# Which query blocks of causal attention are transposed by VectorE and DMA, and when the next pair's weights are split

## The edit

In windows 1 to 25 only query block 3 takes the way of VectorE and DMA; block 2 is transposed by TensorE and split from PSUM like blocks 0 and 1. BT and MV hold one block. Two of the four diagonal squares are copied by VectorE, two by ScalarE. The low part of the moved block is one GpSimd subtraction. The biases of all pairs are loaded once into `bias1`. The high part of the next pair's K weights is made after R0 of the window, and its low part between the two normalisations of that window, where both stood later. `stage` is refilled in four parts, each from SyncE as soon as its part is split, instead of one DMA from ScalarE's queue. The written orders change accordingly.

```diff
-        STEADY_PE = (steps("T0 T1 S0 O0 S1 Q0 S2 K1 S3 B0 V2"), steps("T0 T1 S0 Q0 S1 O0 S2 K1 S3 B0 V2"))
-        STEADY_ACT = (steps("W2 T0 T1 S0 C2 C3 S1 Q0 D0 D1 S2 D2 D3 K1 B0 S3"),
-                      steps("W2 T0 T1 S0 Q0 C2 C3 S1 D0 D1 S2 D2 D3 K1 B0 S3"))
-        STEADY_DVE = (steps("S0 W2 U3 T0 T1 O0 S1 Q0 S2 R0 K1 S3 B0 R1 U2"),
-                      steps("S0 W2 U3 T0 T1 S1 Q0 O0 S2 R0 K1 S3 B0 R1 U2"))
+        STEADY_PE = (steps("T0 T1 S0 O0 S1 T2 Q0 S2 K1 S3 B0 V2"),
+                     steps("T0 T1 S0 Q0 S1 T2 O0 S2 K1 S3 B0 V2"))
+        STEADY_ACT = (steps("T0 T1 S0 W2 C3 Q0 S1 T2 S2 K1 D0 D1 B0 S3"),
+                      steps("T0 T1 S0 W2 C3 Q0 S1 T2 S2 K1 D0 D1 B0 S3"))
+        STEADY_DVE = (steps("S0 T0 T1 U3 W2 S1 T2 Q0 S2 O0 R0 K1 D2 D3 S3 B0 R1"),
+                      steps("S0 T0 T1 U3 W2 S1 T2 Q0 S2 O0 R0 K1 D2 D3 S3 B0 R1"))
...
         def turns(w):
 
-            return CT * w - 2 * moved_windows(w)
+            return CT * w - moved_windows(w)
...
-            sp.dma_start(stage[:], pack1[0]).then_inc(ld_pack, 16)
...
+            def load_part(p, part):
+
+                cols = slice(part * W_COLS, (part + 1) * W_COLS)
+                sp.dma_start(stage[:, cols], pack1[p][:, cols]).then_inc(ld_pack[part], 16)
...
+                for i, j in SP_MOVES:
+                    sp.dma_start(MV[w % 2][j * QUAD:(j + 1) * QUAD, :, i * QUAD:(i + 1) * QUAD],
+                                 BT[w % 2][i * QUAD:(i + 1) * QUAD, :, j * QUAD:(j + 1) * QUAD]
+                                 ).then_inc(moved[w % 2], 16)
+                q = PAIR_OF[(w + 3) // 2] if loads_k(w) else PAIRS
+                if q < PAIRS - 1:
+                    sp.wait_ge(wa_dve, q + 1)
+                    load_part(q + 1, 0)
...
-                act.copy(PT_hi[w % 2][:, 0:c + 1, c * P:(c + 1) * P], MV[w % 2][:, 0:c + 1, c - 2, :]).then_inc(mv_hi, 1)
+                act.copy(PT_hi[w % 2][:, :, c * P:(c + 1) * P], MV[w % 2][:, :, :]).then_inc(mv_hi, 1)
...
-                for c in range(2, CT):
-                    pool.wait_ge(mv_hi, 2 * moved_windows(w) + c - 1)
-                    pool.tensor_tensor(PT_lo[w % 2][:, 0:c + 1, c * P:(c + 1) * P], MV[w % 2][:, 0:c + 1, c - 2, :],
-                                       PT_hi[w % 2][:, 0:c + 1, c * P:(c + 1) * P], ALU.subtract).then_inc(mv_lo, 1)
+                last = (slice(None), slice(None), slice(SEQ - P, SEQ))
+                pool.wait_ge(mv_hi, moved_windows(w + 1))
+                pool.tensor_tensor(PT_lo[w % 2][last], MV[w % 2][:, :, :], PT_hi[w % 2][last],
+                                   ALU.subtract).then_inc(mv_lo, 1)
...
                 normalise(w + 1, 0)
+                if loads_k(w):
+                    split_a(PAIR_OF[(w + 3) // 2], 1)
                 normalise(w + 1, 1)
                 if w == WINDOWS - 4:
                     rstd(6)
-                if loads_k(w):
-                    split_a(PAIR_OF[(w + 3) // 2], 1)
...
+            def turn_diagonal(w, i):
+
+                if i == 2:
+                    dve.wait_ge(bt_done, moved_windows(w + 1))
                     if w >= FIRST_MOVED + 2:
+                        dve.wait_ge(mv_lo, moved_windows(w - 1))
+                part = (slice(i * QUAD, (i + 1) * QUAD), slice(None), slice(i * QUAD, (i + 1) * QUAD))
+                dve.tensor_copy(MV[w % 2][part], BT[w % 2][part]).then_inc(mv_turned, 1)
...
                     elif kind == "R":
                         recip1(w + 1, c)
+                        if c == 0 and loads_k(w):
+                            load_a(PAIR_OF[(w + 3) // 2], 1)
+                    elif kind == "D":
+                        turn_diagonal(w, c)
                     elif kind == "U":
-                        turn_blocks(w + 1 if c == 2 else w, c)
-                        if c == 3 and loads_k(w - 1):
-                            load_a(PAIR_OF[(w + 2) // 2], 1)
+                        turn_blocks(w, c)
```

More of the change, by code:

```diff
@@ L39 @@
 QUAD = P // 4
+MOVED = CT
 MOVES = 16 * 12
@@ L49 @@
 W_COLS = KD * 2 * DH
-PACK = 4 * W_COLS + 6
+PACK = 4 * W_COLS
+BIASES = 6
 QMAX = 127.0
@@ L54, with build @@
 ROUND = 1.5 * 2.0 ** 23
-def build(nc, x, wq0, wk0, wv0, fcT, fcb, wupT, wgateT, wdownT, pack1, bo1, qw, qb, out):
+def build(nc, x, wq0, wk0, wv0, fcT, fcb, wupT, wgateT, wdownT, pack1, bias_all, bo1, qw, qb, out):
     ctx = ExitStack()
@@ L96, in build @@
         WO_lo0 = sb("WO_lo0", [P, 2, D], F32R)
-        bqk = [sb(f"bqk{i}", [P, 4]) for i in range(2)]
-        bv = [sb(f"bv{i}", [P, 2]) for i in range(2)]
+        bias1 = sb("bias1", [P, PAIRS, BIASES])
         qw_sb = sb("qw_sb", [P, KD, D])
@@ L135, in build @@
         memb = ExitStack()
-        BT = [sb(f"BT{i}", [P, CT, 2, P], F32, memb) for i in range(2)]
-        MV = [sb(f"MV{i}", [P, CT, 2, P], F32, memb) for i in range(2)]
+        BT = [sb(f"BT{i}", [P, MOVED, P], F32, memb) for i in range(2)]
+        MV = [sb(f"MV{i}", [P, MOVED, P], F32, memb) for i in range(2)]
         memb.close()
@@ L188, in build @@
         ld_w = [sem(f"ld_w{i}") for i in range(3)]
-        ld_pack = sem("ld_pack")
+        ld_pack = [sem(f"ld_pack{i}") for i in range(4)]
         st_out = sem("st_out")
@@ L212, in build @@
         wa_hi, wa_dve, wa_pool = sem("wa_hi"), sem("wa_dve"), sem("wa_pool")
-        wb_dve, wb_pool, bv_ready = sem("wb_dve"), sem("wb_pool"), sem("bv_ready")
+        wb_dve, wb_pool, bias_ready = sem("wb_dve"), sem("wb_pool"), sem("bias_ready")
+        ld_bias1 = sem("ld_bias1")
         pj_psum, pj_hi, pj_lo = sem("pj_psum"), sem("pj_hi"), sem("pj_lo")
@@ L216, in build @@
         t_psum, pt_hi, t_free = sem("t_psum"), sem("pt_hi"), sem("t_free")
-        bt_zero, bt_done = sem("bt_zero"), sem("bt_done")
+        bt_done = sem("bt_done")
         moved = [sem(f"moved{i}") for i in range(2)]
-        mv_diag, mv_hi, mv_lo = sem("mv_diag"), sem("mv_hi"), sem("mv_lo")
+        mv_diag, mv_turned, mv_hi, mv_lo = sem("mv_diag"), sem("mv_turned"), sem("mv_hi"), sem("mv_lo")
         z_psum, z_hi, z_free = sem("z_psum"), sem("z_hi"), sem("z_free")
@@ L253, in build @@
             0: steps("T0 T1 S0 T2 T3 S1 Q0 S2 K1 A0 S3 V2"),
-            1: steps("T0 T1 S0 S1 Q0 S2 K1 S3 V2"),
+            1: steps("T0 T1 S0 T2 S1 Q0 S2 K1 S3 V2"),
             WINDOWS - 6: steps("T0 T1 S0 O0 S1 T2 T3 Q0 S2 K1 B0 S3 V2 A0"),
@@ L262, in build @@
             0: EVEN_ACT,
-            1: steps("W2 T0 T1 S0 S1 Q0 D0 D1 S2 D2 D3 K1 S3"),
-            WINDOWS - 6: steps("W2 T0 T1 S0 C2 C3 S1 T2 Q0 S2 T3 K1 B0 S3 A0"),
+            1: steps("W2 S0 T0 T1 T2 S1 Q0 D0 S2 D1 K1 S3"),
+            WINDOWS - 6: steps("W2 T0 T1 S0 C3 S1 T2 Q0 S2 T3 K1 B0 S3 A0"),
             WINDOWS - 5: EVEN_ACT,
@@ L270, in build @@
         DVE_ORDER = {w: STEADY_DVE[w % 2] for w in range(2, LAST_MOVED)} | {
-            0: steps("T0 T1 S0 W2 T2 T3 S1 Q0 S2 R0 K1 S3 A0 R1 U2"),
-            1: steps("S0 W2 U3 T0 T1 S1 Q0 S2 R0 K1 S3 R1 U2"),
-            LAST_MOVED: steps("S0 W2 U3 T0 T1 S1 Q0 O0 S2 R0 K1 S3 B0 R1"),
+            0: steps("T0 T1 S0 W2 T2 T3 S1 Q0 S2 R0 K1 S3 A0 R1"),
+            1: steps("S0 U3 W2 T0 T1 T2 S1 Q0 D2 S2 R0 K1 D3 S3 R1"),
+            LAST_MOVED: steps("S0 T0 T1 U3 W2 S1 T2 Q0 S2 O0 R0 K1 D2 D3 S3 B0 R1"),
             WINDOWS - 6: steps("S0 W2 T0 T1 O0 S1 T2 Q0 S2 T3 R0 K1 B0 S3 R1 A0"),
@@ L304, in by_dma @@
             return FIRST_MOVED <= w <= LAST_MOVED
+        SP_MOVES = tuple((i, j) for j in range(CT) for i in range(CT) if i != j)
         def moved_windows(w):
@@ L327, in window_work @@
                 yield kind, c
-        def stage_refill(w):
-            return 1 if w == 0 else PAIR_OF[w // 2 + 1] + 1 if loads_v(w) and w < WINDOWS - 8 else 0
         LN_BANKS = {0: (0, 1), 1: (0, 1), 2: (0, 1), 3: (0, 1), 4: (0, 1), 5: (6, 7)}
@@ L392, in _ @@
                          wdownT.rearrange("(k p) d -> p k d", p=P)).then_inc(ld_w[2], 16)
-            sp.dma_start(stage[:], pack1[0]).then_inc(ld_pack, 16)
-            sp.wait_ge(bt_zero, 1)
+            def load_part(p, part):
+                cols = slice(part * W_COLS, (part + 1) * W_COLS)
+                sp.dma_start(stage[:, cols], pack1[p][:, cols]).then_inc(ld_pack[part], 16)
+            for part in range(4):
+                load_part(0, part)
+            sp.dma_start(bias1[:].rearrange("p a b -> p (a b)"), bias_all[:, :]).then_inc(ld_bias1, 16)
@@ L395, in _ @@
+            sp.wait_ge(wa_dve, 1)
+            load_part(1, 0)
+            sp.wait_ge(wa_pool, 2)
+            load_part(1, 1)
+            load_part(1, 2)
+            sp.wait_ge(wb_pool, 1)
+            load_part(1, 3)
             for w in range(FIRST_MOVED, LAST_MOVED + 1):
-                sp.wait_ge(bt_done, 2 * moved_windows(w + 1))
+                sp.wait_ge(bt_done, moved_windows(w + 1))
                 if w >= FIRST_MOVED + 2:
-                    sp.wait_ge(mv_lo, 2 * moved_windows(w - 1))
@@ L399, in _ @@
[L399 to L405, removed]
```

(95 more changed lines are left out.)

9 lines of the change are left out of this document (1 added, 8 removed).

## The computation

```python
x = x + L1_attn(layernorm(x), ...)          # x: 2 x 512 x 256

q = einsum('bpd,hde->bphe', x, W_Q) + b_Q   # 16 heads of 128
k = einsum('bpd,hde->bphe', x, W_K) + b_K
v = einsum('bpd,hde->bphe', x, W_V) + b_V
scores = einsum('bqhe,bkhe->bhqk', q, k) / sqrt(128)
scores = where(causal, scores, -1e5)
attn = softmax(scores, axis=-1)
z = einsum('bkhe,bhqk->bqhe', v, attn)
out = einsum('bqhe,hed->bqd', z, W_O) + b_O
```

## Where the time went without the edit

| | before |
|---|---|
| median of 3 runs | 539.41 us (539.05 to 539.8) |
| the profiled execution | 537.88 us |
| its span in the trace | 536.1 us |
| TensorE matmuls busy | 505.0 us (94%) |
| VectorE busy | 386.7 us (72%) |
| ScalarE busy | 329.8 us (62%) |
| GpSimd busy | 249.2 us (46%) |
| share of TensorE in the chain that ended last | 68% |
| GpSimd subtraction `PT_lo<-MV,PT_hi` (L1074) | 50 of 1188 ns |
| ScalarE copy `MV<-BT` (L884) | 100 of 400 ns |
| ScalarE `PT_hi<-MV` (L890) | 50 of 562 ns, 16.8 us idle before, for the DMA |
| DMAs `MV<-BT` | 300 of 32 KB, 2.0 us from issue to landing |

### One profiled run, no edit

The page is one execution under the profiler, slowest core; times in us unless marked ns, Lnnn a source line. Parts: engine busy times, 40 slices in busy tenths (PEclk is TensorE's granted clock), DMA queues, the critical chain, the costliest instruction groups (busy, mean ns, idle before and its releaser), DMA issues.

```text
span 536.1 us, 9477 instructions
## 1 busy us (share of the span) xinstructions
PE 505.0 (94%) x3127; PEld 443.3 (83%) x3127; DVE 386.7 (72%) x968; ACT 329.8 (62%) x788; POOL 249.2 (46%) x325
## 2 busy tenths in 40 slices
PE   8999999999999897999999999999999999999972
PEld 7888899998888785988888888888789778899861
DVE  2757776946554976877778678668858886667897
ACT  2446533563545566786876876867778668555552
POOL 2235142433645437456446546635744665422234
PEclk9999999999999999999999999999999999999995
DMA  8900000000000032422423422432432332100002
GB/s 285 349 5 1 1 0 1 1 1 1 2 0 1 0 90 45 113 38 42 115 37 46 113 41 41 113 47 33 111 48 36 91 63 33 17 0 1 2 0 78
DMA packets 89936, 27.38 MB, mean 51 GB/s; under 512 B 82080, under 2 KB 88352, under 8 KB 88864
## 3 DMA queue, kind: packets, MB, share of 16 engines
q1 hardware_dynamic: 87792, 18.37, 16.7%
q10 hardware_dynamic: 2096, 8.41, 4.6%
HBM read 15.88 MB, written 1.05 MB: 32 GB/s over the span
## 4 chain that ended last, share of the span: by engine, by line
PE 68%; DVE 18%; ACT 6%; issue 4%; DMA 2%; POOL 1%; SPq 0%; DVEq 0%; ACTq 0%
PE bank L367 17%; PE bank L368 16%; PE bank L369 16%; DVE SM L1399 3%; PE bank L558 3%; PE bank L620 3%; PE bank L559 3%; PE bank L622 3%; PE bank L621 3%; ACT PR L869 2%; PE bank L631 2%; DMA Wv_sb<-wv 2%; ACT K_hi L863 1%; PE bank L569 1%; DVE K_lo L1389 1%
## 5 line engine op out<-in xcount | busy, mean ns | idle before, releaser
L869 ACT ACTIVATE PR<-SM,nmax 128x128 f32<-128x128 f32 (+3 forms) x128 | 72.2, 564 | 73.0 <-DVE nmax L1399 69.6
L1074 POOL TENSOR_TENSOR PT_lo<-MV,PT_hi 128x384 fp32r<-128x384 f32 (+1 forms) x50 | 58.4, 1188 | 29.5 <-ACT PT_hi L890 29.5
L1399 DVE CUSTOM_DVE_ANT_0 SM<-bank,causal 128x128 f32<-128x128 f32 (+3 forms) x128 | 60.5, 474 | 2.4 <-PE bank L622 2.3
L367 PE MATMUL bank<-XT_hi,W_hi 128*128 128x512 f32 x128 | 51.9, 405 | 5.5 <-issue 3.1
L1019 POOL TENSOR_TENSOR E_lo<-E,E_hi 128x512 fp32r<-128x512 f32 x24 | 31.1, 1300 | 54.6 <-ACT E_hi L793 47.3
L369 PE MATMUL bank<-XT_hi,W_lo 128*128 128x512 f32 x128 | 50.4, 394 | 0.0
L368 PE MATMUL bank<-XT_lo,W_hi 128*128 128x512 f32 x128 | 50.4, 394 | 0.0
L1389 DVE SCALAR_TENSOR_TENSOR K_lo<-bank,bqk,K_hi 128x512 fp32r<-128x512 f32 x32 | 24.0, 750 | 36.3 <-ACT K_hi L863 36.3
L620 PE MATMUL bank<-K_hi,Q_hi 128*128 128x128 f32 (+3 forms) x128 | 43.2, 337 | 3.8 <-DVE K_lo L1389 3.8
L367 PE MATMUL bank<-PT_hi,V_hi 128*128 128x128 f32 (+3 forms) x130 | 41.7, 321 | 3.2 <-issue 2.4
L1065 POOL TENSOR_TENSOR PR<-PR,rec 128x128 f32<-128x128 f32 x32 | 12.9, 403 | 68.2 <-DVE rec L1406 68.2
(11 more groups left out here) (173 smaller groups left out, 1718.5 us busy)
## 6 DMA issues: line engine op xcount, KB each, us to landing
MV<-BT SPq DMA_DIRECT2D x300, 32.0 KB, 2.0
stage<-pack ACTq DMA_DIRECT2D x7, 1027.0 KB, 5.0
stage<-pack SPq DMA_DIRECT2D x1, 1027.0 KB, 16.6
X<-x SPq DMA_DIRECT2D x2, 512.0 KB, 8.8
wraw<-wupT SPq DMA_DIRECT2D x1, 1024.0 KB, 10.5
wraw<-wgateT SPq DMA_DIRECT2D x1, 1024.0 KB, 12.4
wraw<-wdownT SPq DMA_DIRECT2D x1, 1024.0 KB, 14.9
Wk_sb<-wk SPq DMA_DIRECT2D x3, 256.0 KB, 4.6
```

Of the source, the lines that this page charges most:

```text
L367: pe.matmul(dst, a_hi, b_hi, start=first, stop=False, skip_group_check=share)
L869: act.activation(PR[:, c, 0:(c + 1) * P], SM[:, c % 2, 0:(c + 1) * P], ACT.Exp, bias=nmax1[:, c:c + 1], scale=-1.0, accum_out=sum1[:, c:c ...
L1074: pool.tensor_tensor(PT_lo[w % 2][:, 0:c + 1, c * P:(c + 1) * P], MV[w % 2][:, 0:c + 1, c - 2, :], PT_hi[w % 2][:, 0:c + 1, c * P:(c + 1) ...
L1399: dve.tensor_tensor_reduce(SM[:, c % 2, 0:n], bank[2 + c % 2][:, 0:n], causal[:, SEQ - n:SEQ], 1.0, HIGHEST, ALU.add, ALU.min, nmax1[:, c: ...
```

## Forecast, written ahead of the run

The prediction took TensorE to bound windows 1 to 25. Added transposes of 7.4 us less 12 us of gaps and pipeline refilling gave -4.6 us, so about 534.8 us, with a range of 530 to 541 us.

## Measured

New time over old: 0.9975, so close to no change.

| | before | after |
|---|---|---|
| median of 20 runs each, same chip | 539.82 us (538.5 to 540.74) | 538.26 us (536.59 to 540.38) |
| ratio after / before | | 0.9975, 95% interval 0.9964 to 0.9986 |
| the profiled execution | 537.88 us | 537.96 us |
| its span in the trace | 536.1 us | 536.0 us |
| TensorE matmuls busy | 505.0 us | 509.2 us |

The change is faster by 0.25%, about 1.4 us, where 4.6 us had been forecast. The profiled execution of before is one of its faster runs (537.88 us, 1.9 us under its median, with a mean granted clock of 0.989 where 26 other runs of it had 0.983 to 0.989), and that of after took 537.96 us, so the two traces are level and the 1.4 us stand in neither of them.

The account below looks back on a forecast made before the run.

Parts of the forecast that it names:

- TensorE sets the pace: Windows 1 to 25: TensorE busy 48.88, 47.23 and 47.90 of three 50 us stretches, every other engine under 39 of 50.
- the transposes are cheap: On TensorE in windows 1 to 25: three added 128x128 transposes per window at 0.10 us each, 7.4 us in all.
- VectorE and ScalarE would trade about equal work: For the third query block in windows 1 to 25, the two engines exchange about equal work; no size given.
- the gaps go: On TensorE: 12 us back from gaps ahead of K projection, scores and PV product, and from pipeline refilling behind them.
- ScalarE and VectorE have slack: In windows 1 to 25 both have room for the traded work, being busy under 39 of 50 us.
- The part on the K weights: At changes of head pair, splitting K most of a window earlier removes nearly all waits at K projection and scores.
- The way to the slower side: DMAs land no sooner, ScalarE holds their queue, PV waits stay, 4 us of K waits return: about 543 us; slower 0.19.

## Looking back

### Why the direction was right and the gain a third of what was forecast

**The main cause.** The change takes away about 18 us of gaps on TensorE and puts two things in their place: three more transposes per window, 6 to 7.5 us over 25 windows, and a wait ahead of these transposes that sums to 11.5 us. The wait is for a PSUM bank: the third block is transposed into the bank that holds the first, and VectorE has not read that one yet. With these transposes put into another bank, and the product with V waiting for the read of that bank in addition, the kernel took 532.65 us beside 538.26 us for the change as made, and the gap ahead of them fell to under 0.1 us. That single wait cost about 5 us, more than the 3.2 us that the forecast missed by. Summed, 18 us of gaps against 6 to 7.5 us of work and 11.5 us of wait make nearly a draw, and the stretch of these windows took 261.98 us in the trace before and 261.92 us in the trace after; the 1.4 us by which the runs differ are in neither trace and stay unexplained.

**What was right: TensorE sets the pace, and the transposes are cheap.** The forecast charged 7.4 us for 75 transposes of 0.10 us. In the changed kernel three of them take 0.27 us from start to start, and 0.24 us in the kernel with the bank of their own. That VectorE and ScalarE would trade about equal work did not hold: over the kernel ScalarE's busy time fell by 27.8 us and VectorE's rose by 12.0 us.

**What was right, and undersized: the gaps go.** The forecast counted 12 us back. By the starts of the matmuls 18 us went: 6.55 us ahead of the Q and K projections, 5.88 us ahead of the first scores and 5.57 us ahead of the product with V. The forecast read idle times, and part of each gap stands in the pipeline's refilling behind it, for which it allowed too little. What closed the gap ahead of the product with V (one GpSimd subtraction fewer, half the bytes in the DMAs, the refill in parts) no run separates.

**That the direction held was luck.** Two errors nearly cancelled: the gaps gave 6 us more than was counted, and a wait that was not counted took 11.5 us. With the counted 12 us alone, the sum with this wait, 7.4 - 12 + 11.5, would have come out 6.9 us slower.

**The step that failed: the sum had no term for what the added work waits for.** It was 7.4 us for the transposes less 12 us of gaps, -4.6 us: the transposes were priced by how long they run, and the wait for their bank, 11.5 us, stood at nothing, on the ground that ScalarE and VectorE have slack. On average they have; but at the moment in question VectorE is late. Its timeline in the changed kernel shows it:

```profile
322.30 0.16 DVE L1416 RECIPROCAL rec<-sum 128x1 f32<-128x1 f32 x1 [0.22 <-ACT PR L896]
322.45 0.29 DVE L1409 CUSTOM_DVE_ANT_0 SM<-bank,causal 128x128 f32<-128x128 f32 x1
322.67 0.08 DVE L1409 DVE_READ_ACCUMULATOR2_ANT nmax<- 128x1 f32 x1
322.67 0.61 DVE L1420 TENSOR_TENSOR PT_lo<-bank,PT_hi 128x128 fp32r<-128x128 f32 x2
323.55 0.71 DVE L1429 STREAM_TRANSPOSE BT<-PR 128x512 f32<-128x512 f32 x1 [0.27 <-POOL PR L1083]
```

The reciprocal for the last query block (322.30) waits for ScalarE's exponential, and the maximum of the next window's first scores follows; only then, from 322.67, does VectorE read block 0. TensorE could have started block 2 at 322.75, 0.12 us after the start of the matmul ahead of it, and starts it at 323.10. Before the change nothing on TensorE asked for that bank again until the next window.

**Only about half of it came back.** With the bank freed, the stretch of windows 1 to 25 fell from 261.92 to 256.81 us, so 5.1 of 11.5 us came back, 2.0 of them in its first two windows (22.45 to 20.47 us), where the longest of these waits had stood. Most of the rest is found in other waits, 0.3 us in each of six windows for the low part of V and four single ones of 0.4 to 1.0 us, all but one for VectorE, so VectorE's order looks like the next limit. That was not tried: no run put VectorE's read of the first block earlier, which would be the other way to take the wait away. What remains of the difference is not accounted for piece by piece.

**The part on the K weights was wrong in its reason.** The forecast put much of the gain down to splitting the K weights sooner. In the changed kernel, with the split put back to where it is late, the time was 538.59 us beside 538.26 us, no difference that these runs resolve; once the bank was freed, the late split cost about 1.3 us (533.95 beside 532.65 us). On the kernel before, the sooner split alone gave about 2.5 us (ratio 0.9954, 95% interval 0.9923 to 0.9985), although it closed some 10 us of gaps, because the wait ahead of the product with V rose from 5.6 to 11.6 us. So a gap that was closed at one step of TensorE opened in part at the next step that was not ready.

Why the K gaps are gone in the changed kernel even with the late split is known for one of the two. The gap ahead of the projections was hidden by the wait for the bank: with the split late and the bank freed it stood at 6.0 us again, beside 2.7 us with the split sooner. The gap ahead of the first scores stayed closed in that kernel too, and its cause was not tried. The trace before has ScalarE copying two diagonal squares right ahead of K's high part, for which K's low part and the first scores then wait; in the new order K's high part stands ahead of these copies:

```profile
337.47 0.83 ACT L884 COPY MV<-BT 32x256 f32<-32x256 f32 x2
338.33 0.69 ACT L863 ACTIVATE K_hi<-bank,bqk 128x512 fp32r<-128x512 f32 x1
```

**The way to the slower side did not occur.** It was that the DMAs, still twelve per window, would land no sooner and the product with V would go on waiting. ScalarE's wait for them, 200 to 455 us, fell from 14.9 us in 12 times before to 1.2 us in 4 after:

```profile
ACT PT_hi L890 <- DMA MV<-BT: 14.9, 12, 2.0
```

```profile
ACT PT_hi L916 <- DMA MV<-BT: 1.2, 4, 0.4
```

SyncE issues these DMAs in both kernels; one takes as long to issue as before (0.60 us beside 0.61) and lands in 1.8 instead of 2.0 us with half the bytes. In the trial of the sooner K split on the kernel before, ScalarE once waited 3.66 us for the squares while a refill of 1 MB was in flight with them; in the changed kernel the refill comes in four parts of 256 KB behind the moves, and the moves are half as large. Which of the two prevents it there was not tried.

**The free columns of the shared bank.** The first block fills 128 of the bank's columns and the third 384, together the 512 columns that other matmuls of this kernel write into one bank, so both could be written side by side; no run tried it. The Trainium skill, "PSUM — Partial Sum Buffer", in the section "PSUM bank collisions raise a hardware error", says that two engines may not use one bank and quadrant at the same time even at different addresses. By that rule the free columns are no way out, and the wait is one for the bank as a whole. No run here shows a collision; what the runs show is that another bank removes the wait.

### What to carry to other kernels

When work is moved onto the engine that sets the pace, price it with its waits: for each added instruction, name the buffer it writes and look in the trace for when the last reader of that buffer is done, not only for how long the instruction runs. Judge a closed gap together with the next step in the engine's order: some 10 us closed at one place gave about 2.5 us at the end here. And read gaps on a pipelined engine from start to start; the idle column shows only part of them (0.19 of the 0.35 us between 322.75 and 323.10).

### What the runs showed of the hardware

The clock of TensorE can fall after a wait that looks small. In window 1 of the changed kernel the transposes waited 2.59 us, from about 195 to 197.57; the granted clock was 0.54 between 197.5 and 200 and 0.82 between 200 and 203, that is 1.2 GHz for most of these 5.5 us. Stretches of the changed kernel (us, PE, PEld, DVE, ACT, POOL, clock, DMA share, GB/s), and the starts of two pairs of equal matmuls:

```profile
194.00:197.50 3.50, 0.98 (x10) 0.84 (x8) 2.49 (x8) 2.05 (x7) 0.97 (x2) 1.00 0.01 2
197.50:200.00 2.50, 2.43 (x9) 2.24 (x10) 1.15 (x4) 0.66 (x2) 0.00 (x0) 0.54 0.13 20
200.00:203.00 3.00, 3.00 (x13) 2.49 (x12) 0.81 (x2) 1.29 (x4) 0.00 (x0) 0.82 0.20 27
203.00:206.00 3.00, 2.71 (x18) 2.14 (x17) 2.60 (x8) 1.69 (x4) 1.00 (x3) 1.00 0.21 27
```

```profile
199.21 0.63 PE L369 MATMUL bank<-XT_lo,W_hi 128*128 128x512 f32 x1
199.64 0.63 PE L370 MATMUL bank<-XT_hi,W_lo 128*128 128x512 f32 x1
...
202.00 0.39 PE L369 MATMUL bank<-XT_lo,W_hi 128*128 128x512 f32 x1
202.23 0.39 PE L370 MATMUL bank<-XT_hi,W_lo 128*128 128x512 f32 x1
```

A matmul of 512 columns is followed after 0.43 us at the lower level and after 0.23 us at the higher. The first two windows took 22.45 us in the changed kernel and 20.51 us before, so the wait and the clock together cost 1.9 us there.

Which wait is followed by a fall is not settled by its length. In the kernel before, a wait of 2.13 us at 206 to 208 left the granted clock at 1.00. With the third block in a bank of its own the longest wait of this part was 1.02 us, and the granted clock was 0.87 from 203 to 206 and 0.67 from 206 to 210; with the K split late in addition it stayed at 1.00, though TensorE was busy for no more of the time just before (1.62 and 2.20 us of the two stretches of 3 us from 200 to 206, beside 1.64 and 2.44 us). From 206 to 210, in the kernel before and in these two:

```profile
206.00:210.00 4.00, 1.87 (x9) 1.43 (x8) 3.73 (x10) 2.16 (x6) 3.07 (x3) 1.00 0.19 30
206.00:210.00 4.00, 4.00 (x14) 3.26 (x14) 3.25 (x10) 2.78 (x9) 3.15 (x4) 0.67 0.26 64
206.00:210.00 4.00, 2.90 (x14) 2.19 (x13) 4.00 (x12) 3.07 (x10) 3.44 (x4) 1.00 0.25 66
```

The Trainium skill, "TensorE: Matmul & The Clock Gate", in the section "The HAM clock gate (the "warmup" mystery)", says that the throttled state is the default and that activity releases it; the trace agrees, with 0.54 after the wait of 2.59 us and 1.00 from 203 on, when TensorE had been busy again.
